# Indirect DMAs given out in short runs, each awaited before the next, in a four-layer graph kernel

**Profile.** The page is one execution under the profiler, slowest core; times in us unless marked ns, Lnnn a source line. Parts: engine busy times, 40 slices in busy tenths (PEclk is TensorE's granted clock), DMA queues, the critical chain, the costliest instruction groups (busy, mean ns, idle before and its releaser), DMA issues. The chain is left out here.

```text
span 2868.9 us, 58297 instructions
## 1 busy us (share of the span) xinstructions
PE 1764.6 (62%) x16222; PEld 1306.1 (46%) x16222; DVE 2220.0 (77%) x4872; ACT 1125.5 (39%) x3658; POOL 1641.1 (57%) x1665
## 2 busy tenths in 40 slices
PE   5856556656665656563878787465666633342787
PEld 4644444444444444442537577355555523342322
DVE  7878899989988999893843333599989845569898
ACT  1225565656665656562522220011111100067444
POOL 1026666666666666665477777777777777300000
PEclk8975666566566565665868999788888866655999
DMA  7942222222222222225622223454566553300000
GB/s 213 365 184 53 52 54 53 54 52 53 55 52 51 55 54 53 53 53 180 203 70 61 58 61 75 107 140 129 173 172 194 173 153 102 94 12 0 1 0 11
DMA packets 399308, 267.12 MB, mean 93 GB/s; under 512 B 321456, under 2 KB 349293, under 8 KB 399073
## 3 DMA queue, kind: packets, MB, share of 16 engines
q1 hardware_dynamic: 306278, 87.81, 14.2%
q10 hardware_dynamic: 41472, 118.96, 11.5%
q0 software_dynamic: 51488, 59.40, 8.3%
HBM read 158.59 MB, written 107.47 MB: 93 GB/s over the span
## 5 line engine op out<-in xcount | busy, mean ns | idle before, releaser
L1241 POOL DMA_INDIRECT sorted_edges<-r_load,r_to x800 | 848.7, 1061 | 289.7 <-issue 240.6
L807 POOL DMA_INDIRECT hsrc<-h,edges x808 | 770.7, 954 | 356.9 <-issue 208.8
L1031 PE MATMUL ps<-rwin,there 120*125 120x256 bf16 x800 | 175.8, 392 | 263.0 <-DVE there L850 263.0
L1555 ACT ACTIVATE w_work<-w_work 128x384 f32<-128x384 f32 (+1 forms) x160 | 85.8, 536 | 593.7 <-DVE w_work L1756 466.5
L1049 PE MATMUL ps<-hot,lo 125*128 125x400 bf16 (+2 forms) x1000 | 263.6, 443 | 50.0 <-DVE hot L866 49.5
L875 DVE TENSOR_TENSOR prod<-ps,hsrc 125x1024 f32<-125x1024 f32 x200 | 242.7, 1214 | 42.2 <-DVE at L897 35.1
L1031 PEld LDWEIGHTS ps<-rwin,there 120*125 120x125 bf16 x800 | 138.5, 201 | 300.7 <-issue 300.7
L1004 PE MATMUL ps<-AO,hsrc 125*64 125x64 f32 x1616 | 195.9, 316 | 122.7 <-DVE AO L930 122.3
L1419 PE MATMUL ps<-w_work 128*128 128x64 bf16 x1000 | 130.0, 209 | 226.9 <-DVE R L1764 225.4
L968 ACT ACTIVATE prod<-prod 125x64 f32<-125x64 f32 x800 | 194.2, 245 | 174.0 <-DVE prod L875 174.0
L1004 PEld LDWEIGHTS ps<-AO,hsrc 125*64 125x64 f32 x1616 | 179.9, 224 | 157.7 <-issue 157.7
(11 more groups left out here) (412 smaller groups left out, 3833.9 us busy)
## 6 DMA issues: line engine op xcount, KB each, us to landing
w_work<-sorted_edges ACTq DMA_DIRECT2D x42, 1000.0 KB
r_load<-in_edge_attr_dram SPq DMA_DIRECT2D x80, 312.5 KB
dstrow<-dst_rows SPq DMA_DIRECT2D x101, 234.4 KB
sorted_edges<-A ACTq DMA_DIRECT2D x10, 2000.0 KB, 9.8
A<-counts SPq DMA_DIRECT2D x12, 1600.0 KB
counts<-A ACTq DMA_DIRECT2D x4, 4000.0 KB, 30.6
sorted_edges<-A ACTq DMA_DIRECT2D x15, 1000.0 KB, 9.5
hsrc<-h,edges POOLq DMA_INDIRECT x808, 2.4
```

The costliest lines, as they stand in the source:

```text
L807: g.indirect_dma_start(out=hsrc[:, s, t, :], out_offset=None, in_=S.h0[:, :], in_offset=bass.IndirectOffsetOnAxis(ap=edges.bitcast(I32)[:, ...
L1031: mm = pe.matmul(S.ps[0:TP, t * 256:(t + 1) * 256], there[:, t * TP:(t + 1) * TP], rwin[:, s, :], start=True, stop=True, skip_group_check= ...
L1241: g.indirect_dma_start(out=S.sorted, out_offset=bass.IndirectOffsetOnAxis(ap=to[:, hf, t:t + 1], axis=0), in_=load[:, hf, t, :], in_offset ...
```

**Old kernel.**

| what | value |
| --- | --- |
| median of 3 runs | 2872.31 us (2870.63 to 2872.9) |
| the profiled execution: time, span | 2870.62 us, 2868.9 us |
| PE, PEld busy | 1764.6 us (62%), 1306.1 us (46%) |
| DVE busy | 2220.0 us (77%) |
| ACT busy | 1125.5 us (39%) |
| POOL busy | 1641.1 us (57%) |
| DMA over the span | 267.12 MB, mean 93 GB/s |
| first and last start of a gather (L807) | 201.8 and 1328.4 us |
| first and last start of a scatter (L1241) | 1334.9 and 2471.6 us |

**Computes.**

```python
edge_index = jnp.stack([src, dst])
h = jnp.maximum(_layernorm(x, axis=-1), 0.0)
x = x + _L0_gnn_ref(h, src, dst, ...)          # Q[src] . K[dst] per head, softmax over heads, sum of V[src] into dst
h = jnp.maximum(_layernorm(x, axis=-1), 0.0)
x = x + _L1_gnn_ref(h, edge_index, ...)        # two Chebyshev convolutions, K = 3
h = jnp.maximum(_layernorm(x, axis=-1), 0.0)
x = x + _L2_gnn_ref(h, edge_attr_64, ...)      # below
h = jnp.maximum(_layernorm(x, axis=-1), 0.0)
x = x + _L3_gnn_ref(h, fc_w, attn_w, src, dst) # attention over incoming edges
return x

# _L2_gnn_ref
message = jax.nn.relu(node_feats[edge_index[1]] + edge_feats)
message_reduce = jax.ops.segment_sum(message, edge_index[0], num_segments=num_nodes)
h = (1.0 + eps) * node_feats + message_reduce
...
```

**Modification.** In attention GpSimd waits behind the fourth of the eight gathers until that gather has landed, and only then gives out the other four. In the sort it waits behind every fifth scatter until all scatters of the half so far have landed: behind the fifth and behind the tenth of each half. Each wait is followed by an increment of a semaphore that nothing waits for (`carrier`), and nothing else is changed.

```diff
                     g.indirect_dma_start(out=hsrc[:, s, t, :], out_offset=None, in_=S.h0[:, :],
                                          in_offset=bass.IndirectOffsetOnAxis(ap=edges.bitcast(I32)[:, s, 4, t:t + 1], axis=0)
                                          ).then_inc(got[s][t], 16)
+                    if t == HT - 1:
+                        g.wait_ge(got[s][t], seen)
+                        g.sem_inc(q["carrier"], 1)
...
     FEW = 2
+    RUN = HALF // 2
     TAKE = 2
...
                     for t in range(HALF):
                         g.indirect_dma_start(out=S.sorted, out_offset=bass.IndirectOffsetOnAxis(ap=to[:, hf, t:t + 1], axis=0),
                                              in_=load[:, hf, t, :], in_offset=None).then_inc(qr[f"sc{hf}"], 16)
+                        if t % RUN == RUN - 1:
+                            g.wait_ge(qr[f"sc{hf}"], c * (16 * HALF) + 16 * (t + 1))
+                            g.sem_inc(qr["carrier"], 1)
```

**Forecast.** GpSimd was taken to become attention's slowest engine and to set the scatters' pace and the end. The sum 2872 + 70 (attention) + 300 (scatter waits) - 40 (loads) gave about 3200 us, between 3080 and 3360.

**After the run.** The edit cost 16.8% of the run time.

With the waits the kernel takes 3356.32 us (median; 3347.64 to 3362.25) against 2871.92 us without (2867.81 to 2875.38): the ratio is 1.1684, with a 95% interval of 1.1669 to 1.1699, or 484 us more. The profiled execution has a span of 3358.0 us, 489 us more than before.

What follows compares the result with a forecast made beforehand.

Steps and rivals of the forecast that it cites:

- The step that GpSimd's waits come out at the end in both loops: Attention and sort: GpSimd becomes the slowest engine in attention and sets the scatters' pace and end, so its waits lengthen the kernel.
- The term for attention: Wait behind the fourth gather: 0.5 to 0.9 us more for each of 101 sets, about 70 us.
- The idea that slack takes up a part: Attention: some 1.5 us between the last gather's landing and VectorE's product absorbs part of each set's wait.
- The term for the scatters: Sort: 160 added waits, each about 1.5 us and up to 2.6, taken as 1.9 us, 300 us in all.
- The credit for loads that no longer delay GpSimd: Sort: the 49 us in which scatters wait for something other than issue mostly go, minus 40 us.
- The way to the other side: Shorter backlog speeds scatters averaging 1061 ns, slack hides attention's waits: near 2860 us; chance of faster 0.04.

**Why the prediction came out as it did.**

The main cause of the slowdown is the time until an indirect DMA has landed and GpSimd has answered, which the change lays bare 261 times on GpSimd, the engine that gives the transfers of both loops out. The number that shows it: with every halt kept at its place, but each for a transfer given out some five microseconds before, the kernel took 2874.17 us against 2874.24 without halts (ratio 1.0001, 0.9991 to 1.0011), while the same halts for the latest transfer made 3356 us of 2872. With each halt for the transfer one before the last it took 3106 us.

The forecast was 3200 us, between 3080 and 3360. Its mechanism held, but both of its main terms were too small. That the range still held the 3356 us is partly luck: they lie 4 us inside its upper end, and single executions ran up to 3362.25.

The step that GpSimd's waits come out at the end in both loops held. With attention's wait alone the kernel took 3029 us, with the scatters' waits alone 3197 us; the two increments, 155 and 323 us, make 478 of the 484 us. The stretch behind the last scatter stayed at 397 us.

The term for attention was mis-sized: it was forecast at 70 us and measured 159. The prediction made the step from the awaited fourth gather to the fifth 2.4 us of landing, counted from the gather's start, plus an estimated 0.5 us for GpSimd's answer, 2.9 in all. The step measured 3.67 us, and both parts were larger: by the trace's records of the semaphores the awaited gather landed 2.88 us after its start (median), and GpSimd started the next one 0.77 us after that. The 2.4 us were right as a median over all gathers, but the fourth is not like all: in 97 of 101 sets SyncE issued a load of 234 KB (`dstrow`) while it was under way. In the kernel before, a fourth gather landed after 2.71 us where that load fell into it (23 of those with complete records) and after 2.42 us where it did not (50). That the load is the reason was read from these records and not isolated by a run. The Trainium skill's page "Perfetto Trace Analysis", section "DMA Instruction — SWDGE (GPSIMD)", says that the profiled end of such an instruction is the last written descriptor and not the end of the data's move; the trace agrees, as the fourth gather is profiled for 0.94 us and landed 1.94 us after that end. With 3.67 us a set of eight takes at least 7 x 1.25 + 3.67 = 12.4 us against a measured 1286.4 / 101 = 12.7 us, and 11.2 before.

The idea that slack takes up a part was right in kind: the halts were 275 us long and attention grew by 159, for GpSimd waited 101 us less for TensorE to free a buffer (128.1 us before, 27.5 after) and 16 us less for the edge table.

The term for the scatters was mis-sized as well, at 300 us for 160 waits of 1.9 us. The halts were 418.3 us long in 158 waits, 2.65 us each in place of the usual gap of 0.30, so a halt cost about 2.35 us and all of them some 370 us. The parts are the same as in attention: the awaited scatters had landed 2.78 us (behind a fifth) and 2.22 us (behind a tenth) after the start of the last one, and GpSimd gave out the next one 0.80 and 0.90 us after that (medians). Only the 2.6 us that the prediction gave as the upper end, for fuller queues, came near, and no run tests whether fuller queues are the reason. The Trainium skill's page "DMA: Bandwidth & Descriptors", section "Anatomy of one DMA — SWDGE (gpsimd) path", gives a fixed cost of about 2.0 us for each DMA, most of it the receipt of the write; the shortest landing of an awaited scatter here, 2.19 us after its start, agrees in size, though no run here separates the receipt from the rest.

The credit for loads that no longer delay GpSimd was put at 40 us and was about 22: beyond the usual gap these waits fell from 42 us (49.1 in 22 waits) to 20 (20.2 in one wait). It was small for a reason that the totals hid: one single wait ahead of the second chunk, 37.1 us long, made up most of it and fell only to 20. The shorter preparation, 1041 ns for a scatter against 1061, gave another 16 us, which the prediction had not counted. So 370 - 22 - 16 = 332 us, against a measured growth of 330 in that stretch.

The way to the other side, faster scatters from a shorter backlog that outweigh the waits, did not come about. Those 16 us are all that the preparation gave back.

TensorE accounts for little of it: its mean granted clock fell from 0.734 to 0.699 over the longer span, but its busy time rose by only 30 us (1764.6 to 1794.4) in 489.

**What to carry to other kernels.**

When the engine that issues the transfers sets the pace, a wait for its latest transfer costs the rest of the landing and the engine's answer, about 2.4 us here beyond the usual gap, and it comes out at the end once the slack at that place is used up. If a bound on what is in flight is wanted, wait for a transfer several issues back: here a lag of three gathers or four scatters cost nothing that could be measured, and a lag of one still cost 232 us where the latest transfer cost 484. Before a landing time goes into a sum, look at the landing of the transfer that will be awaited and not at the median of all, here 2.9 us against 2.4, and take the waiting engine's answer from a wait that the trace shows, here 0.77 us against the 0.5 that was estimated.

**What the runs showed of the hardware beyond what was expected.**

A wait on a semaphore that is already met and an increment of one cost no time between two indirect DMAs: the gap was 0.30 us with them and without. A wait that is not yet met ends late on GpSimd: its next gather started 0.77 us after the landing, in all 101 sets, while VectorE started a product 0.12 us after one. And the landing of a transfer seems to depend on what else is moving. A fourth gather landed after 2.71 us where a load of 234 KB was issued while it was under way and after 2.42 us where none was. With one transfer of lag the halt behind a tenth scatter had a median of 1.19 us, and that behind a fifth, into whose run SyncE's load of the other half fell, 2.10 us. Both were read as coincidences in the traces and not isolated by a run.
